# Nine small loads of the first stage issued from ScalarE's queue instead of SyncE's

### Which function is being tuned?

```python
def L0(x, w, W_base, b_base, As, Bs):              # 8 experts, rank 16
    out  = einsum('btc,oc->bto', x, W_base) + b_base
    h    = einsum('btc,erc->bter', x, As)
    return out + einsum('bter,eor,be->bto', h, Bs, w) * 2.0
def L1(x, y, weight, mask, bias):                  # 8 weights of 256x256
    w_bot = einsum('bg,got->bot', y, weight * mask)
    return einsum('bnt,bot->bno', x, w_bot) + bias
x = x + L0(x, cond_8, ...)
x = x + L1(x, cond_8, ...)
x = x + L2(x, cond_8, ...)    # gated MLP: two chosen experts and a shared one, width 1024
x = x + L3(x, cond_8, ...)    # gated MLP of one chosen expert, width 512
```

### What does the change do?

The two loads of `cond_er`, the two of `bs_nat`, and those of `as_nat`, `mask_nat`, `wb`, `b0_col` and `b1_col` go from SyncE's program to the head of ScalarE's program, ahead of its first wait. SyncE keeps `cond_r`, the four loads of the L1 weights, x and everything behind.

```diff
@@ sync
-            load_l1(0)
-            for k in range(KD):
-                sp.dma_start(bs_nat[:, k, :, :], lora_b[:, k * P:(k + 1) * P, :].rearrange("e p r -> p e r")
-                             ).then_inc(s_bs, 16)
-            load_l1(1)
...
-                    sp.dma_start(cond_er[:, b:b + 1], bass.AP(cond.tensor, b * G, [[1, G], [0, R], [1, 1]])
...
-            sp.dma_start(as_nat[:, :], lora_a.rearrange("e r c -> (e r) c")).then_inc(s_as, 16)
-            load_l1(2)
-            load_l1(3)
-            sp.dma_start(mask_nat[:, :, :], l1_mask.rearrange("(k p) d -> p k d", p=P)).then_inc(s_mask, 16)
-            sp.dma_start(wb[:, :, :], w_base.rearrange("(k p) d -> p k d", p=P)).then_inc(s_wb, 16)
+            for n in range(G // 2):
+                load_l1(n)
             load_x(0, 0)
             load_x(0, 1)
-                sp.dma_start(b0_col[:, :], b_base.rearrange("(k p) -> p k", p=P)).then_inc(s_b0, 16)
-                sp.dma_start(b1_col[:, :], l1_bias.rearrange("(k p) -> p k", p=P)).then_inc(s_b1, 16)
@@ scalar
+            with nc.allow_non_contiguous_dma(reason="columns"):
+                for b in range(B):
+                    act.dma_start(cond_er[:, b:b + 1], ...).then_inc(s_er, 16)
+            for k in range(KD):
+                act.dma_start(bs_nat[:, k, :, :], ...).then_inc(s_bs, 16)
+            act.dma_start(as_nat[:, :], ...).then_inc(s_as, 16)
+            act.dma_start(mask_nat[:, :, :], ...).then_inc(s_mask, 16)
+            act.dma_start(wb[:, :, :], ...).then_inc(s_wb, 16)
+            with nc.allow_non_contiguous_dma(reason="columns"):
+                act.dma_start(b0_col[:, :], ...).then_inc(s_b0, 16)
+                act.dma_start(b1_col[:, :], ...).then_inc(s_b1, 16)
             act.wait_ge(ident_ok, 1)
             act.wait_ge(s_cond, 16)
             for g in range(G):
                 nc.scalar.activation(diag[:, g, :], ...)
```

More of the change, by code:

```diff
@@ L194, in load_x @@
                              ).then_inc(s_x[b][c], 16)
-            load_l1(0)
-            for k in range(KD):
-                sp.dma_start(bs_nat[:, k, :, :], lora_b[:, k * P:(k + 1) * P, :].rearrange("e p r -> p e r")
-                             ).then_inc(s_bs, 16)
-            load_l1(1)
-            with nc.allow_non_contiguous_dma(reason="columns"):
-                for b in range(B):
-                    sp.dma_start(cond_er[:, b:b + 1], bass.AP(cond.tensor, b * G, [[1, G], [0, R], [1, 1]])
-                                 ).then_inc(s_er, 16)
-            sp.dma_start(as_nat[:, :], lora_a.rearrange("e r c -> (e r) c")).then_inc(s_as, 16)
-            load_l1(2)
-            load_l1(3)
-            sp.dma_start(mask_nat[:, :, :], l1_mask.rearrange("(k p) d -> p k d", p=P)).then_inc(s_mask, 16)
-            sp.dma_start(wb[:, :, :], w_base.rearrange("(k p) d -> p k d", p=P)).then_inc(s_wb, 16)
+            for n in range(G // 2):
+                load_l1(n)
             load_x(0, 0)
             load_x(0, 1)
-            with nc.allow_non_contiguous_dma(reason="columns"):
-                sp.dma_start(b0_col[:, :], b_base.rearrange("(k p) -> p k", p=P)).then_inc(s_b0, 16)
-                sp.dma_start(b1_col[:, :], l1_bias.rearrange("(k p) -> p k", p=P)).then_inc(s_b1, 16)
             def load_quad(slot, gate, up, down):
@@ L332, in _ @@
         def _(act):
+            with nc.allow_non_contiguous_dma(reason="columns"):
+                for b in range(B):
+                    act.dma_start(cond_er[:, b:b + 1], bass.AP(cond.tensor, b * G, [[1, G], [0, R], [1, 1]])
+                                  ).then_inc(s_er, 16)
+            for k in range(KD):
+                act.dma_start(bs_nat[:, k, :, :], lora_b[:, k * P:(k + 1) * P, :].rearrange("e p r -> p e r")
+                              ).then_inc(s_bs, 16)
+            act.dma_start(as_nat[:, :], lora_a.rearrange("e r c -> (e r) c")).then_inc(s_as, 16)
+            act.dma_start(mask_nat[:, :, :], l1_mask.rearrange("(k p) d -> p k d", p=P)).then_inc(s_mask, 16)
+            act.dma_start(wb[:, :, :], w_base.rearrange("(k p) d -> p k d", p=P)).then_inc(s_wb, 16)
+            with nc.allow_non_contiguous_dma(reason="columns"):
+                act.dma_start(b0_col[:, :], b_base.rearrange("(k p) -> p k", p=P)).then_inc(s_b0, 16)
+                act.dma_start(b1_col[:, :], l1_bias.rearrange("(k p) -> p k", p=P)).then_inc(s_b1, 16)
             act.wait_ge(ident_ok, 1)
```

### What did one profiled run look like?

One profiled execution on the slowest core, in us unless ns is written; L12 is line 12 of the kernel. 1 busy time (PEld: TensorE's weight loads), 2 busy tenths in 40 slices (PEclk: granted clock), 3 DMA queues, 4 the chain that ended last, 5 costly groups with the idle time before them and its releaser, 6 DMA issues.

```text
span 506.5 us, 6673 instructions
## 1 busy us (share of the span) xinstructions
PE 494.2 (98%) x2238; PEld 409.5 (81%) x2238; DVE 213.2 (42%) x334; ACT 214.4 (42%) x389; POOL 133.0 (26%) x126
## 2 busy tenths in 40 slices
PE   4999999999999999999999999999999999999996
PEld 4788788888888888888888888888888888888884
DVE  2865543333333333334655443333333333544534
ACT  5344344433433344443544344443444333654442
POOL 0021132223222222223222352223222222262210
PEclk9999999999999999999999999999999999999999
DMA  7974660300403004012030030300400000000202
GB/s 172 361 169 70 97 153 0 124 0 0 124 1 94 30 0 124 0 47 79 0 126 0 2 123 1 123 2 0 124 0 0 0 1 0 0 1 0 84 0 83
DMA packets 51263, 29.30 MB, mean 58 GB/s; under 512 B 32176, under 2 KB 45104, under 8 KB 51248
## 3 DMA queue, kind: packets, MB, share of 16 engines
q1 hardware_dynamic: 51248, 29.13, 20.5%
HBM read 27.02 MB, written 2.10 MB: 57 GB/s over the span
## 4 chain that ended last, share of the span: by engine, by line
PE 95%; DVE 2%; SPq 1%; DMA 1%; issue 0%; ACT 0%; DVEq 0%
PE bank L624 60%; PE bank L635 20%; PE bank L639 10%; PE bank L567 2%; DMA l_nat<-in_L_cond_weight_dram 1%; PE bank L546 1%; DVE w_nat L721 1%; PE bank L683 1%; PE bank L538 1%; SPq L188 1%; PE bank L504 0%; PE bank L552 0%; DVE x_f L788 0%; DVE x_f L836 0%; SPq L204 0%
## 5 line engine op out<-in xcount | busy, mean ns | idle before, releaser
L817 DVE SCALAR_TENSOR_TENSOR h_f<-g_f,w_pass,bank 128x512 f32<-128x512 f32 x96 | 71.8, 747 | 172.5 <-PE bank L624 172.3
L432 ACT ACTIVATE h_hi<-h_f 128x512 fp32r<-128x512 f32 x112 | 70.8, 632 | 172.8 <-DVE h_f L817 150.2
L624 PE MATMUL bank<-x_hi,gu_hi 128*128 128x512 f32 x448 | 138.3, 390 | 0.0
L624 PE MATMUL bank<-x_hi,gu_lo 128*128 128x512 f32 x448 | 138.1, 389 | 0.0
L624 PE MATMUL bank<-x_lo,gu_hi 128*128 128x512 f32 x448 | 138.1, 389 | 0.0
L825 DVE TENSOR_TENSOR h_lo<-h_f,h_hi 128x512 fp32r<-128x512 f32 x112 | 79.3, 708 | 77.6 <-ACT h_hi L432 77.6
L298 POOL TENSOR_TENSOR gu_lo<-raw_gu,gu_hi 128x512 fp32r<-128x512 f32 x48 | 61.9, 1290 | 178.3 <-ACT gu_hi L389 178.3
L624 PEld LDWEIGHTS bank<-x_lo,gu_hi 128*128 128x128 f32 x448 | 84.1, 188 | 17.5
L624 PEld LDWEIGHTS bank<-x_hi,gu_lo 128*128 128x128 f32 x448 | 84.1, 188 | 17.5
L624 PEld LDWEIGHTS bank<-x_hi,gu_hi 128*128 128x128 f32 x448 | 83.9, 188 | 17.2
L428 ACT ACTIVATE g_f<-bank 128x512 f32<-128x512 f32 x96 | 57.3, 597 | 78.7 <-PE bank L624 78.7
(11 more groups left out here) (82 smaller groups left out, 195.2 us busy)
## 6 DMA issues: line engine op xcount, KB each, us to landing
raw_gu<-n_L_cond_skill_gate_dram SPq DMA_DIRECT2D x8, 512.0 KB, 3.8
raw_gu<-in_L_cond_skill_up_dram SPq DMA_DIRECT2D x8, 512.0 KB, 5.4
raw_dn<-n_L_cond_skill_down_dram SPq DMA_DIRECT2D x8, 512.0 KB, 6.2
l_nat<-in_L_cond_weight_dram SPq DMA_DIRECT2D x4, 512.0 KB, 5.6
x_nat<-in_x_dram SPq DMA_DIRECT2D x4, 512.0 KB, 9.8
raw_gu<-_L_cond_shared_gate_dram SPq DMA_DIRECT2D x4, 512.0 KB, 5.5
raw_gu<-in_L_cond_shared_up_dram SPq DMA_DIRECT2D x4, 512.0 KB, 6.3
raw_dn<-_L_cond_shared_down_dram SPq DMA_DIRECT2D x4, 512.0 KB, 7.2
```

The lines of the kernel that those rows point to most:

```text
L432: nc.scalar.activation(h_hi[:, c, :], h_f[:, c, :], ACT.Copy).then_inc(hhi_ok, 1)
L624: mm = nc.tensor.matmul(bank[:, :], w[:, slot, a * KD + k, :], y[:, k, tokens(b, c)], start=(n == 0), stop=(n == 3 * KD - 1))
L817: nc.vector.scalar_tensor_tensor(out=h_f[:, c, :], in0=g_f[:, c, :], scalar=w, in1=lin_ps[:, :], op0=ALU.mult, op1=ALU.mult).then_inc(h_ok, 1)
```

### How fast was the old version?

| | before |
|---|---|
| time, median of 3 runs | 510.5 us |
| the profiled execution's own time | 508.29 us |
| span of the profiled execution | 506.5 us |
| TensorE busy | 494.2 us (98%) |
| VectorE busy | 213.2 us (42%) |
| ScalarE busy | 214.4 us (42%) |
| GpSimd busy | 133.0 us (26%) |
| share of TensorE in the chain that ended last | 95% |
| mean granted TensorE clock | 1.000 |

### What happened to the run time?

Slower: a run takes 1.3% more time than it did.

The kernel takes 516.11 us (median of 6 runs, 515.38 to 516.64 us) against 509.09 us before (median of 6 runs, the three of the first table among them). The ratio is 1.0133, with a 95% interval of 1.0113 to 1.0153: slower by 1.3%, about 7 us.

A forecast was written before the change was run, and what follows sets the result against it. TensorE was taken to bound the kernel: a first-matmul shift of 2.7 to 4.5 us, less about 2.0 us of standing still, gave +0.7 to +2.5 us. The middle, +1.6 us, gave 512.1 us, range 509.0 to 515.0 us.

The forecast's parts named there:

- TensorE bounds the kernel: TensorE has next to no gaps from about 19.3 us to the end; the change is worth its effect on that moment.
- The start waits for ScalarE: Before TensorE's first matmul at 5.57 us, ScalarE's table load begins at 3.73 us; nine issues would stand ahead of it.
- Nine issues cost about 5.7 us: At ScalarE's head, nine issues at 0.64 us each end at about 6.4 us, shifting the first matmul about 2.7 us.
- The stall: On ScalarE, the issue behind the `bs_nat` loads could add up to 1.8 us, making the shift 4.5 us.
- The sum: First-matmul shift less TensorE's regained standing still: +0.7 us without a full queue, +2.5 us with it; middle +1.6 us.
- The weights come earlier: With only large loads on SyncE, L1 weights come earlier and TensorE's gaps can vanish, giving back about 2.0 us.
- The other side: ScalarE issues at half SyncE's price, 2.9 us; diagonals start near 3.7 us; 2.0 us gained, 508.5 us; no separate chance.

### Why was the prediction wrong?

The forecast was 512.1 us, in a range of 509.0 to 515.0 us; measured were 516.11 us. The direction was forecast, and the size was over four times too small: +1.6 us against +7.0 us.

The main cause: ScalarE's queue drained its many tiny packets slowly while SyncE's large loads used the same DMA engines (342 packets in a microsecond, against 1,213 alone), and ScalarE's next issue, `as_nat`, then took 4.63 us, as if it had to wait for room. That the queue was full is read from such issues; no view shows it. Two things hang on that queue, TensorE's first matmul and `bs_nat`: the one came 10.45 us late, the other landed at 18.8 us instead of 6.1 us. With the large loads held back until the first five small loads were issued and `as_nat` had landed, the nine issues took 6.67 us instead of 13.17 us. With the two `bs_nat` loads alone put back on SyncE's queue, the kernel took 510.09 us, a ratio of 1.002 to the kernel before (0.9998 to 1.0041), against 1.0133 for the whole change.

Point by point:

- *TensorE bounds the kernel, so the change is worth what it does to the moment when TensorE stops having gaps.* Right. The second token transposes start 7.70 us later, and the span is 7.9 us longer.
- *The start waits for ScalarE, and nine issues stand ahead of the diagonals.* Right: table load and first matmul both moved by 10.45 us.
- *Nine issues cost about 5.7 us, by the 0.64 us that four of them took on SyncE, and a full queue adds up to 1.8 us, so the first matmul shifts by 2.7 to 4.5 us.* This is the step that failed: it shifted by 10.45 us. The price held only with nothing large beside the queue: 6.67 us with the large loads held back. Beside the large loads the two `bs_nat` issues took 3.70 us and the `as_nat` issue behind them 4.63 us, and the nine 13.17 us. The stall was named, but its size was taken from SyncE's queue, which carried small and large loads in turn with no second queue beside it. Of the 6.5 us that the large loads added, the order made 4.7 us: with `bs_nat` issued ahead of the four-byte `cond_er` loads, the issues ended at 9.35 us instead of 14.09 us and the kernel took 512.29 us.
- *The small loads land in time.* The sum had no term for this. `bs_nat` landed 11.2 and 14.0 us after its issues instead of about 4 us, and VectorE had to wait for `mask_nat` until 21.34 us. With the diagonals moved to VectorE, so that the issues no longer delayed the first matmul, the kernel still took 515.27 us: TensorE stood until 18.55 us for `bs_nat`. About 2.0 us of that run's loss (an estimate) came through a lower clock behind that stop, 0.50 of the full one.
- *The weights come earlier, so standing still gives back about 2.0 us.* The size was nearly right, the reason was not, so this was luck: 10.45 us of delay at the first matmul had become 7.70 us at the second token transposes, so 2.75 us came back. But the first weights came later, at 8.25 us on VectorE instead of 5.41 us, and TensorE had no gap left because it started at 16.02 us, when the last of them had landed. With the diagonals moved to VectorE the first matmul had to wait for weights until 8.40 us.
- *The other side: issues at half SyncE's price, with the diagonals as early as before.* It did not come about; even undisturbed the nine cost 6.67 us, where SyncE had taken 6.09 us. With the first weights at 8.25 us, diagonals at the old time would not have let TensorE start as before either.

What stays open: why the four-byte packets move so slowly (30 beside 614 from 5 to 7 us, and few with nothing large beside them too) and slow the other queue's loads; why the 64-byte packets got about as many turns as the large ones behind `cond_er`, and 511 beside 294 ahead of it; and how much a queue takes ahead before it stops its engine, since the runs give no single number for it.

The Trainium skill, DMA: Bandwidth & Descriptors, section "Issuing engines are not separate DMA queues", says that transfers from several engines end up on the same 16 DMA engines and that issuing from several only saves the time to initiate, "which is usually small relative to the DMA itself". The first half is what these runs show. The second does not hold here: initiating took 13.17 us of ScalarE's time, and for `as_nat` 4.63 of the 13.4 us from the start of its issue to its landing.

### What carries over to other kernels?

An issue on a compute engine's queue is work in that engine's program order, and its price depends on what moves beside it: time it with the large loads running, not by its length on an idle or shared queue. In this kernel loads of thousands of tiny packets should not stand ahead of the first work that others wait for, and four-byte packets not ahead of loads that are needed soon. When a load is moved to another queue, ask for its landing time as well as for its issue; here the kernel was still slower by 1.1% when the late issues no longer held the first matmul, through the late landing and a lower clock behind it.

### What did the runs show of the hardware?

- The price of the same nine issues ranged from 6.67 us to 13.17 us by what moved on the other queue.
- Two queues with packets of 64 bytes and 1 KB got turns of about the same number in the changed kernel: 342 and 285 packets from 9 to 10 us. It is no fixed share: with `bs_nat` issued ahead of `cond_er` it was 511 and 294.
- With four-byte packets at the head, ScalarE's queue got 30 through beside 614 from 5 to 7 us, and with nothing large beside it all of its packets came to 176 from 3 to 4 us, against 1,213 two microseconds later. They slowed the other queue too: SyncE's got 102 packets through from 4 to 5 us, and 294 with the four-byte loads issued behind `bs_nat`.
- With the diagonals made on VectorE, TensorE stood still for 3.93 us in the middle of the stage, and the granted clock fell to 0.50 (1.2 GHz), where 16 matmuls took 3.62 us instead of 1.95 us. In the changed kernel TensorE started 7.62 us later and then worked without a gap at 1.00. By the stop and the lower clock together, the earlier start was worth only 0.51 us at the second token transposes.
